# First set of projections as plain products, and the order of work at stage changes

### What is the reference?

```python
h = einsum('bct,bcd->bdt', x, W[condition])        # mixing: 2048 tokens x 512
qkv = silu(h @ qkv_w.T)                            # 32 heads of 128; q, k, v
scores = einsum('bhnd,bhmd->bhnm', q, k) * decay   # blocks of 32 tokens
attn = einsum('bhnm,bhmd->bhnd', scores, v)
normed = norm_w * attn * rsqrt(mean(attn*attn) + EPS)
x1 = x + (sigmoid(h @ gate_w.T) * normed) @ out_w.T
# then a gated feed-forward with low-rank additions (A: "ranks"), and a linear layer
```

### Which lines change?

Set 0 is computed as eight plain float32 block products (here 16 matmuls of 512 columns, with no sums of blocks and no split) straight from the raw weights and the mixed states. These weights are loaded into `raw_o`, and the copies of the mixed states for the first half go to `vt`. All counts of sets on the semaphores move by one. Half of the copies of mixing weights for the first half go to ScalarE. The output projection in set V0 starts behind P2 instead of P6. At the change of halves the sums of squares, the means, the square root (one for both chunks) and the scaling stand at other sets. Before the feed-forward part, the order of rank products, gathers (a fifth buffer), transposes and weight splits is another.

```diff
-LEFT = [[(1, 0, "a"), (1, 1, "b"), (1, 2, "c"), (2, 0, "d")],
-        [(1, 1, "first"), (1, 2, "a")],
+LEFT = [[(1, 0, "aa"), (1, 1, "bb"), (1, 2, "cc"), (2, 0, "de")],
+        [(1, 1, "__"), (1, 2, "aa")],
 ...
 def outs_from(n):
-    return P6 if n % 8 == V0 else P1
+    return P2 if n % 8 == V0 else P1
 ...
+            sp.dma_start(raw_first, set_w[0]).then_inc(ld_first, 16)
+            sp.wait_ge(ld_gath[1], 16 * TPC)
             load_raw(1)
+            load_raw(2)
 ...
+            def first_sums(i, r, c, signals):
+                pe.wait_ge(ld_first, 16)
+                pe.wait_ge(mix_out, 4 * c + 4)
+                for half in range(2):
+                    for k in range(2):
+                        mm = pe.matmul(banks[4 + i][:, :], raw_first[:, 2 * r + half, col(k)],
+                                       mixed_at[2 * c + half][:, k, :], start=(half + k == 0),
+                                       stop=(half + k == 2))
+                mm.then_inc(p_done, signals)
 ...
             for i in range(8):
-                mix(i, banks[i])
-            for n in range(NSETS):
+                mix(i, banks[(i + 4) % 8])
+            first_sums(0, 0, 0, 1)
+            first_sums(1, 1, 0, 1)
+            first_sums(2, 0, 1, 1)
+            first_sums(3, 1, 1, 4)
+            for n in range(1, NSETS):
 ...
-            def root(c):
-                at = sq_acc[:, ck(c % CPH)]
-                act.wait_ge(rec_done, c + 1)
-                act.activation(at, at, ACT.Sqrt).then_inc(rstd_done, 1)
+            def form_first(i):
+                at = result_at(0, [0, 3, 2, 1][i])
+                act.wait_ge(p_done, [1, 2, 3, 7][i])
+                act.activation(at, banks[4 + i][:, :], ACT.Tanh, scale=0.5).then_inc(formed, 1)
+            def root(half):
+                act.wait_ge(rec_done, 2 * half + 2)
+                act.activation(sq_acc[:, :], sq_acc[:, :], ACT.Sqrt).then_inc(rstd_done, 1)
 ...
-            def first_set(n):
+            def first_set():
 ...
-                for i in range(2):
+                mixing_more(0)
+                mixing_more(1)
+                for i in range(4):
                     mixed(i)
-                left_hi(0, 0)
                 right_hi(0, P1)
-                for i in range(2, 4):
-                    mixed(i)
-                for i in range(4, 6):
+                for i in range(4, 8):
                     mixed(i)
                 right_hi(0, P5)
-                snap_copy(0, 0)
 ...
@@ VectorE, in a set @@
+                if n == SETS:
+                    mean(0, bank_s)
                 if n == SETS + V0:
-                    mean(0, bank_out[0])
+                    mean(1, bank_o)
                 if n == SETS + V1:
-                    mean(1, bank_out[1])
-                if n == SETS + Q0:
+                    scale_o(0, 0)
+                    scale_o(0, 1)
                     add_x(0, 0)
                     add_x(0, 1)
-                    scale_o(1, 0)
-                    scale_o(1, 1)
+                if n == SETS + Q0:
+                    add_x(1, 0)
+                    add_x(1, 1)
 ...
@@ ScalarE, ahead of the feed-forward part @@
             copy_at(1)
-            root(2)
+            ffn_hi(0, 0, 0)
             x1_his(1)
+            ffn_hi(0, 1, 0)
             copy_at(2)
-            root(3)
+            ffn_hi(0, 2, 0)
             copy_at(3)
+            lora_hi(0, 0, 1)
             ranks_hi(0)
-            ffn_hi(0, 0, 0)
-            lora_hi(0, 0, 1)
-            ffn_hi(0, 1, 0)
-            ffn_hi(0, 2, 0)
+            root(1)
             funit(0, 0)
             funit(0, 1)
+            copy_at(4)
+            copy_at(5)
```

More of the change, by code:

```diff
@@ L63 @@
 GROUP_END = [P5, P2, P4]
-LEFT = [[(1, 0, "a"), (1, 1, "b"), (1, 2, "c"), (2, 0, "d")],
-        [(1, 1, "first"), (1, 2, "a")],
[L68 to L72, removed]
+LEFT = [[(1, 0, "aa"), (1, 1, "bb"), (1, 2, "cc"), (2, 0, "de")],
+        [(1, 1, "__"), (1, 2, "aa")],
+        [(1, 0, "cc"), (1, 1, "ee")],
+        [(0, 2, "__"), (1, 0, "aa"), (1, 1, "bb"), (1, 2, "cc")]
+        ] + 4 * [[(1, 0, "aa"), (1, 1, "bb"), (1, 2, "dd")]]
+MIXED = [(c, k) for c in range(2) for k in range(4)]
 UNITS = HEADS * NC
@@ L91, in col, with left_count, sum_count @@
     return slice(n * w, (n + 1) * w)
+def left_count(w):
+    return w - 1
+def sum_count(n):
+    return n - 1
 def released_by(w):
@@ L206, in build @@
         tg_flat = tg[:, 0].rearrange("p h c n -> p (h c) n")
[L207 to L212, removed]
+        h_b11, h_b21, h_b12, h_b22 = (
+            [vt[:, 2 * i:2 * i + 2, :], late] for i, late in enumerate(
+                [tg_flat[:, 0:2, :], qk[:, 1], tg_flat[:, 2:4, :], qk[:, 0]]))
+        h_t1, h_t2 = [qk[:, 0], h_b11[1]], [qk[:, 1], h_b11[1]]
+        h_t3, h_t4 = [tg[:, 1, 0], h_b12[1]], [tg[:, 1, 1], h_b11[1]]
+        mixed_at = [h_b11[0], h_b21[0], h_b12[0], h_b22[0]]
+        t_from = [h_b11, h_t1, h_t2, h_b21, h_t3, h_b22, h_t4]
+        raw_first = raw_o[:, :, :].rearrange("p a (b f) -> p (a b) f", f=2 * P)
         acc0 = sb("acc0", [P, KH, HALF])
@@ L311, in build @@
         ones_set = sem("ones_set")
-        ld_ag = [sem(f"ld_ag{n}") for n in range(4)]
+        ld_ag = [sem(f"ld_ag{n}") for n in range(5)]
         ridx_done, rk_hi_done, rk_lo_done = sem("ridx_done"), sem("rk_hi_done"), sem("rk_lo_done")
@@ L410, in _ @@
                     sp.wait_ge(t1_done, UPH - 4)
-                    for b in range(2):
-                        sp.dma_start(tg_flat[:, 2 * b:2 * b + 2, :], h_spill[b]).then_inc(ld_h[0], 16)
+                    sp.dma_start(h_b11[1], h_spill[0]).then_inc(ld_h[0], 16)
+                    sp.dma_start(h_b12[1], h_spill[2]).then_inc(ld_h[0], 16)
                 load_raw(w)
@@ L421, in _ @@
                     sp.wait_ge(s_done, UPH)
-                    for b in range(2):
-                        sp.dma_start(qk[:, b], h_spill[2 + b]).then_inc(ld_h[1], 16)
+                    sp.dma_start(h_b22[1], h_spill[3]).then_inc(ld_h[1], 16)
+                    sp.dma_start(h_b21[1], h_spill[1]).then_inc(ld_h[1], 16)
                     sp.wait_ge(out_done, KH * PAIRS)
@@ L563, in _ @@
             split_x1(1)
-            for g in range(4, NG):
-                gather_a(g)
+            gather_a(4)
             pool.wait_ge(sq_added, UNITS)
@@ L585, in _ @@
             next_lora(0, 2)
+            gather_a(5)
+            gather_a(6)
             split_x1(2)
+            gather_a(7)
             split_x1(3)
@@ L618, in mix @@
                 pe.wait_ge(ld_x[c], 16)
-                pe.wait_ge(mixw_done, 4 * (c + 1))
+                pe.wait_ge(mixw_done, [2, 4, 8, 12][c])
+                if c < CPH:
+                    pe.wait_ge(mixw_more, 2 * c + 2)
+                if i == 8:
+                    pe.wait_ge(formed, 4)
                 for t in range(TPC):
@@ L625, in product @@
             def product(n, j):
-                pos, dst = n % 8, bank_of(n, ROLE[j])
-                if n % SETS == 0:
+                pos, dst, before = n % 8, bank_of(n, ROLE[j]), 3 * sum_count(n)
+                if n in (1, SETS):
                     pe.wait_ge(t_lo_done, 7 * (n // SETS) + j + 1)
                 if j in (P1, P6, P7):
-                    pe.wait_ge(s_lo_done, 3 * (n - pos + 2 if pos in (V0, V1) else n) + GROUP_OF[j] + 1)
+                    w = n - pos + 2 if pos in (V0, V1) else n
+                    pe.wait_ge(s_lo_done, 3 * left_count(w) + GROUP_OF[j] + 1)
                 if j == P1 and n >= 2:
                     pe.wait_ge(formed, 4 * (n - 2) + 4)
-                if j == P5 and n >= 1:
-                    pe.wait_ge(joined, 3 * (n - 1) + 1)
+                if j == P5 and n >= 2:
+                    pe.wait_ge(joined, before - 3 + 1)
                 if j == P6:
-                    pe.wait_ge(snapped, 3 * n + 1)
-                if j == P2 and n >= 1:
-                    pe.wait_ge(joined, 3 * (n - 1) + 3)
+                    pe.wait_ge(snapped, before + 1)
+                if j == P2 and n >= 2:
+                    pe.wait_ge(joined, before - 3 + 3)
                 if j == P7:
-                    pe.wait_ge(snapped, 3 * n + 3)
+                    pe.wait_ge(snapped, before + 3)
                 if j == P3:
-                    pe.wait_ge(snapped, 3 * n + 2)
+                    pe.wait_ge(snapped, before + 2)
                 if j == P4:
-                    pe.wait_ge(joined, 3 * n + 2)
+                    pe.wait_ge(joined, before + 2)
                 opens = j in (P1, P5, P2)
@@ L703, in sum_squares @@
                 pe.wait_ge(sq_added, UPH * (c // CPH + 1) - 1 + c % CPH)
[L704 to L707, removed]
+                pe.wait_ge(ones_set, 1)
+                if c % CPH == 0:
+                    pe.wait_ge(masked, UPH * (c // CPH + 1))
+                else:
+                    pe.wait_ge(t1_done, UPH * (c // CPH + 1))
                 pe.matmul(dst[:, :], ones[:, :], sq_acc[:, ck(c % CPH)], start=True, stop=True
```

(153 more changed lines are left out.)

108 lines of the change are left out of this document (49 added, 59 removed).

### Where does the old version spend its time?

One profiled execution on the slowest core, in us unless ns is written; L12 is line 12 of the kernel. 1 busy time (PEld: TensorE's weight loads), 2 busy tenths in 40 slices (PEclk: granted clock), 3 DMA queues, 4 the chain that ended last, 5 costly groups with the idle time before them and its releaser, 6 DMA issues.

```text
span 2483.2 us, 41448 instructions
## 1 busy us (share of the span) xinstructions
PE 2387.6 (96%) x16360; PEld 2004.3 (81%) x16360; DVE 1435.4 (58%) x2044; ACT 1131.9 (46%) x1919; POOL 721.6 (29%) x789
## 2 busy tenths in 40 slices
PE   5999999999999999899999999999999899999998
PEld 4888878888888887788888888888887688888887
DVE  5555555555565557755555555555555455555558
ACT  4645455555455454645454555454553322222223
POOL 5223232323323322333232323232234321111111
PEclk9999999999999999999999999999999899999999
DMA  3211111111111112211111111111114121112122
GB/s 128 77 46 54 37 54 54 45 46 45 54 50 61 45 62 96 79 46 45 46 54 37 54 54 46 53 38 54 58 43 160 36 79 57 53 55 60 51 68 77
DMA packets 98600, 146.39 MB, mean 59 GB/s; under 512 B 6768, under 2 KB 76784, under 8 KB 97520
## 3 DMA queue, kind: packets, MB, share of 16 engines
q1 hardware_dynamic: 90480, 119.93, 14.7%
q0 software_dynamic: 7936, 23.86, 3.3%
HBM read 135.38 MB, written 8.39 MB: 58 GB/s over the span
## 4 chain that ended last, share of the span: by engine, by line
PE 83%; DVE 8%; issue 4%; ACT 4%; DMA 0%; POOL 0%; DVEq 0%; ACTq 0%; SPq 0%
PE bank L352 25%; PE bank L354 24%; PE bank L353 24%; PE bank L682 4%; PE bank L670 2%; DVE s_lo L1269 1%; ACT snap L972 1%; PE bank L789 1%; ACT s_hi L954 1%; DVE vt L1296 1%; DVE tg L1296 1%; DVE sm L1304 1%; ACT wo_hi L964 1%; PE bank L621 1%; PE bank L913 1%
## 5 line engine op out<-in xcount | busy, mean ns | idle before, releaser
L352 PE MATMUL bank<-t_hi,s_hi 128*128 128x512 f32 x1344 | 548.0, 408 | 32.4 <-ACT snap L972 10.3
L354 PE MATMUL bank<-t_hi,s_lo 128*128 128x512 f32 x1344 | 528.4, 393 | 0.0
L353 PE MATMUL bank<-t_lo,s_hi 128*128 128x512 f32 x1344 | 528.0, 393 | 0.0
L1269 DVE TENSOR_TENSOR s_lo<-raw,s_hi 128x512 fp32r<-128x512 f32 (+1 forms) x384 | 327.2, 862 | 86.4 <-ACT s_hi L954 84.8
L972 ACT ACTIVATE snap<-bank 128x512 f32<-128x512 f32 x384 | 228.7, 596 | 285.2 <-PE bank L354 284.9
L352 PEld LDWEIGHTS bank<-t_hi,s_hi 128*128 128x128 f32 x1344 | 254.1, 189 | 107.3 <-issue 27.7
L1336 DVE TENSOR_TENSOR acc<-acc,bank 128x512 f32<-128x512 f32 x240 | 164.8, 687 | 295.3 <-PE bank L354 295.2
L495 POOL TENSOR_TENSOR sq_acc<-sq_acc,sq 128x512 f32<-128x512 f32 x124 | 166.0, 1339 | 540.8 <-ACT sq L992 540.8
L479 POOL TENSOR_TENSOR raw<-raw 128x256 f32<-128x256 f32 x128 | 100.7, 787 | 716.8 <-DMA raw<-set_w_dram 716.7
L354 PEld LDWEIGHTS bank<-t_hi,s_lo 128*128 128x128 f32 x1344 | 253.6, 189 | 55.0
L353 PEld LDWEIGHTS bank<-t_lo,s_hi 128*128 128x128 f32 x1344 | 254.6, 189 | 46.0
(11 more groups left out here) (135 smaller groups left out, 4361.7 us busy)
## 6 DMA issues: line engine op xcount, KB each, us to landing
raw<-set_w_dram SPq DMA_DIRECT2D x128, 512.0 KB, 3.8
raw_o<-out_w_dram SPq DMA_DIRECT2D x32, 512.0 KB, 4.5
fraw<-ffn_w_dram SPq DMA_DIRECT2D x33, 256.0 KB, 2.6
mb<-misc_dram SPq DMA_DIRECT2D x32, 129.0 KB, 4.1
acc<-x_tok_dram SPq DMA_DIRECT2D x4, 1024.0 KB, 6.2
xst<-x_t_dram SPq DMA_DIRECT2D x4, 1024.0 KB, 11.5
out_dram<-res SPq DMA_DIRECT2D x16, 256.0 KB, 2.0
h_spill_dram<-hst SPq DMA_DIRECT2D x4, 512.0 KB, 5.1
```

Source lines behind the costliest of these rows:

```text
L352: pe.matmul(dst, w_h, x_h, start=first, stop=False, skip_group_check=open_bank)
L353: pe.matmul(dst, w_h, x_l, start=False, stop=False, skip_group_check=open_bank)
L354: return pe.matmul(dst, w_l, x_h, start=False, stop=last, skip_group_check=open_bank)
L1269: dve.tensor_tensor(s_lo[:, w % 2, GROUPS[g], :], raw[:, w % 2, GROUPS[g], :], s_hi[:, w % 2, GROUPS[g], :].bitcast(F32), ALU.subtract).th ...
```

### How fast was the old version?

| | before |
|---|---|
| median of 3 runs | 2487.61 us |
| profiled execution, its own time | 2485.01 us |
| its span in the profile | 2483.2 us |
| TensorE matmul busy | 2387.6 us (96%) |
| VectorE busy | 1435.4 us (58%) |
| ScalarE busy | 1131.9 us (46%) |
| GpSimd busy | 721.6 us (29%) |
| mean granted TensorE clock | 0.993 |

### Faster or slower?

Faster: a run takes 1.6% less time than it did.

The kernel after took 2448.02 us (median of 4 runs, 2446.27 to 2448.53) beside 2487.07 us before (4 runs): ratio 0.9838, 95% interval 0.9821 to 0.9855. It is 39 us faster, inside the range 2443 to 2468, and 6 us faster than the likeliest case.

A forecast was written before the change was run, and what follows sets the result against it. TensorE (96% busy) was taken to bound the kernel, so its idle time counts: start 8 + projection 19 + middle 5 + end 3 = 35 us, less 1 for collisions, gives 2454 us, range 2443 to 2468.

The forecast's parts named there:

- the likeliest case: Whole kernel: 35 us of TensorE idle time saved, less 1 for new collisions, giving 2454 us.
- The output projection, forecast 19 us: 14 first value sets: one more 1.4 us block product ahead nearly covers the wait for wo_lo, saving 18 to 20 us.
- The start, forecast 8 us: First set as 16 plain products ending near 40 us, second set's halves ready at 40 to 41: 8 us saved.
- No half-clock products: Start of the second set: no products at half clock as at 47.47 us before (0.77 us for one).
- The change of halves, forecast 5 us: Middle: most of 12.0 us waits behind snap stand here; spreading VectorE's two means over two sets, joining roots saves 5 us.
- this joining of the two roots: Middle: the two square roots made one, counted with the spread means in a saving of 5 us.
- The end, forecast 3 us: Waits for agt (4.6 us and more) come from ScalarE's order and the late ranks; changed order saves 3 us.
- The case for a slower kernel: Half-clock plain products (about 28 us), second set 6 us later, projection waits only move: about 2495 us; slower by over 0.2%: 0.03.

### Why was the prediction right, and where it was wrong?

The kernel is 39.1 us faster (2487.07 to 2448.02), where 33 to 34 were forecast: TensorE sets the time, its busy time stayed (2387.6 and 2387.1 us), and the change takes away its waits. Nearly half of the gain is one move, the output projection of a value set behind one more block product (18.5 to 18.9 us); the rest came at the start (7.2 us), at the change of halves (4.0) and around the rank products (9.6).

**The output projection, forecast 19 us: right, and the main cause.** In 14 value sets TensorE stood 1.43 us until VectorE had made wo_lo, and the change puts a block product of 1.43 us, which needs nothing new, ahead of the projection. With this move made alone in the kernel before the time fell from 2487.33 to 2468.45 us, and with it undone alone in the kernel after it rose from 2448.02 to 2466.48: 18.9 and 18.5 us, nearly half of the result. In the trace the stages with value sets are 17.8 us shorter; with the move alone they are 20.2 us shorter, so the rest of the change gives back a little: block product P6 ahead of it now waits about 0.3 us for a rounded half, as VectorE makes another one a place later.

**The start, forecast 8 us: near in size (7.2), with two steps wrong.** That the first set needs no rounded halves, and that 16 plain products cost about 14.2 us (13.90 measured), held. The prediction had the plain products end near 40 us, with the halves of the second set ready at 40 to 41, a figure it assumed and worked out from no row. Mixing starts 3.7 us earlier (13.21, before 16.90), the plain products end at 35.8 us, and TensorE then stands 5.61 us for the rounded half s_lo: the halves set the start of the second set, and that it came at 41.43 us (before 47.47), close to the forecast, is in part luck. "No half-clock products" there did not hold either: behind that wait the first 5.3 us of the second set run at a granted clock of 0.50. How the gain splits was tried in one run each. The early mixing alone, with the split products of the kernel before, left 0.2 us at the fourth set (84.40 and 84.63 us), with a longer half-clock stretch in that execution. With the weight loads no longer held back in the kernel after, mixing began 1.8 us later and 1.4 us were lost. So the larger part of the 7.2 us is left to the plain products, which let the halves be made beside them; they were not tried without the early mixing.

**The change of halves, forecast 5 us: near in size (4.0 by the means), the reading behind it wrong.** The prediction said that two means with reciprocals of 3.35 us come in one set and are then spread over two. They stood at the ends of two value sets before (996.79 and 1009.86 us), and stand one set earlier each after (966.70 and 978.18). Of the waits behind snap there, the longest stands behind a square root that waits for such a reciprocal:

```profile
1009.86 3.35 DVE L1343 RECIPROCAL sq_acc<-sq_acc 128x512 f32<-128x512 f32 x1
...
1010.39 1.28 ACT L1009 ACT_TABLE_LOAD   x1
...
1013.24 0.63 ACT L1009 ACTIVATE sq_acc<-sq_acc 128x512 f32<-128x512 f32 x1 [1.57 <-DVE sq_acc L1343]
...
1014.51 0.58 ACT L972 ACTIVATE snap<-bank 128x512 f32<-128x512 f32 x1
...
1015.23 0.47 PE L352 MATMUL bank<-t_hi,s_hi 128*128 128x512 f32 x1 [3.63 <-ACT snap L972]
```

After, the one root starts at 985.04 us, when both reciprocals are done (978.18 + 3.35). The prediction also credited this joining of the two roots. With the joined root put back behind the first value set, ScalarE did stand for the reciprocal and TensorE got a wait of 2.12 us in the second value set, but one of 1.84 us later went away, and the stretch stayed at 204.1 us (201.7 to 204.2 with the root in its new place, 206.6 to 207.9 with the old code). The place of the joined root is not the cause. What is left is that the means and the scaling come earlier on VectorE, and that there are one root and two table loads fewer; which of these gives the 4.0 us stays open, as none was undone alone.

**The end, forecast 3 us: the term that was mis-sized; it measured 9.6 us** (6.3 up to the later rank products, 3.3 behind that). The prediction counted part of one wait of TensorE, 4.6 us for agt (the copy of transposed rank weights). That wait did not go: one of 4.77 us for a gather stands in its place. The gain came from a chain ahead of it, which the prediction left out. In the kernel before, the stretch has on ScalarE, VectorE and TensorE

```profile
1915.09 1.08 ACT L1129 ACTIVATE agt<-bank 128x512 f32<-128x512 f32 x2 [4.13 <-PE bank L775]
...
1919.87 3.35 DVE L1343 RECIPROCAL sq_acc<-sq_acc 128x512 f32<-128x512 f32 x1
...
1923.26 0.63 ACT L1009 ACTIVATE sq_acc<-sq_acc 128x512 f32<-128x512 f32 x1 [7.08 <-DVE sq_acc L1343]
1923.79 1.06 ACT L1129 ACTIVATE agt<-bank 128x512 f32<-128x512 f32 x2
...
1924.91 0.48 PE L789 MATMUL bank<-acc,agt 128*128 128x256 f32 x1 [2.07 <-ACT agt L1129]
```

and in the kernel after

```profile
1885.53 3.35 DVE L1393 RECIPROCAL sq_acc<-sq_acc 128x512 f32<-128x512 f32 x1
1885.68 1.09 ACT L1182 ACTIVATE agt<-bank 128x512 f32<-128x512 f32 x2 [7.62 <-PE bank L826]
...
1890.01 1.09 ACT L1182 ACTIVATE agt<-bank 128x512 f32<-128x512 f32 x2 [2.73 <-PE bank L826]
```

ScalarE works in order. A square root that nothing needed soon stood 7.08 us for a reciprocal, which in turn stood on VectorE behind a mask that waits for a rank product; the copies for the next rank product and the weight splits were queued behind, and TensorE waited 2.07 us. After, the reciprocal starts before that mask, and no copy waits for it. With only the mean and the root put back in their old order the same stretch grew by 3.1 to 4.6 us and the time from 2448.02 to 2451.71 us. So this order is most of the 6.3 us (one run); the earlier weight splits are the likely remainder, since before TensorE waited 0.78 and 1.39 us more ahead of the first feed-forward products, and that was not tried alone. In the 3.3 us behind that, a wait of 3.60 us (rk_lo) became 0.33 and 1.45 us for gathers through one buffer and 0.79 us for rk, so a wait taken away was mostly replaced by others. The rest goes with the clock: behind the 3.60 us the first 5.1 us of the feed-forward products ran at a granted clock of 0.72 (0.50 for 5.4 us with the projection moved alone), and behind the shorter wait at 1.00.

**The case for a slower kernel did not come.** It was that the plain products run at half clock and that the projections only move their waits. The plain products took 13.90 us, not twice that; the granted clock was 1.00 from 12 to 36 us, with mixing directly before them and no idle time between. And the projection's waits did not move on: with it moved alone, eight sets took 113.5 us and not 114.9.

### What carries over to other kernels?

Where an engine waits the same short time again and again for an operand that another engine makes in order, look for work of its own that is ready and as long as the wait, and put it ahead; 1.4 us in 14 places was nearly half of this gain. On an in-order engine, an instruction that nobody needs soon but that waits for a late input holds back all behind it: price such a chain by what stands behind it, not by the wait that TensorE shows. A wait made earlier or later on such an engine can also cost nothing, if it swallows another one; and a gain under about 2 us in one stage cannot be read from two traces alone, as the same code took 201.7 to 204.2 us at the change of halves in four executions, and half-clock stretches fall differently from one execution to the next.

### What did the runs show of the hardware?

**Copies on VectorE slow down while GpSimd adds.** In the kernel before, the first copies of mixing weights run beside GpSimd's sums, and eight take 4.39 us; eight of the same copies later, with GpSimd idle, take 1.96 us.

```profile
13.66 0.73 POOL L479 TENSOR_TENSOR raw<-raw 128x256 f32<-128x256 f32 x1
13.69 4.39 DVE L1247 COPY mixw<-gath 32x128 f32<-32x128 f32 x8 [8.13 <-DMA gath<-cond_w_dram,gidx]
...
51.35 1.96 DVE L1247 COPY mixw<-gath 32x128 f32<-32x128 f32 x8
```

GpSimd's additions take 0.72 to 0.73 us, and the first four copies start 0.7 to 0.8 us apart: they go one for one. In the kernel after, two copies take 0.46 us; in the run with the loads not held back 1.23 us, again beside a GpSimd sum. The Trainium skill, "SBUF — State Buffer", section "SBUF: two separate sides", has VectorE and GpSimd share a port pair by an exclusive lock that is held for a whole instruction; by that rule, these traces agree.

**Loads in flight delay the small gathers.** The first gathered mixing weights are there at 13.69 us in the kernel before, with the second set's weights and small tables loaded at once, and at 11.17 us with these held back; with only the wait before the loads taken away it is 12.94 us.

**Table loads are 1.28 us each** in every trace here (at 978.82 us with the root put back, for one). The Trainium skill, "ScalarE: Activation LUTs", section "What ACT_TABLE_LOAD costs", gives about 1283 ns, which agrees, and a further drain of about 1380 ns at each switch, which these traces do not show. In the kernel after a load at 983.75 follows an activation that ends at 983.73, and the square root starts at 985.04.

**The half-clock stretch of the second set varied in length.** After idle times of 5.3 to 5.9 us the second set ran at a granted clock of 0.50 until about 50.8 us from 47.47 (before), 47.1 from 41.43 (after), 45.4 from 42.53 (after, with the projection put back) and 52.8 from 45.73 (before, with early mixing): 2.9 to 7.1 us.
